# Two transformer blocks on one core: inputs and result in the order of the partitions in memory, transposes done before the launch, and the fold's scales from sums of squares

## The chip, the cores and the metric

The kernel runs on one core of a Trainium2 chip. The metric is the device time of one launch in microseconds. The engines are PE (matrix products), DVE (VectorE), ACT (ScalarE), POOL (GpSimd) and SP (which here only issues transfers). "PEld" is PE's loading of weights, which overlaps its products. An engine name with q (SPq, ACTq) is that engine's queue of issued transfers.

## What is computed

Everything runs on `x` of 4 batches x 1024 rows x 256 columns, with a context of 4 x 77 rows x 256. Four residual parts follow one another:

```python
x = x + L0_xattn(_layernorm(x), ctx, keep_mask, Wq, bq, Wk, bk, Wv, bv, Wo, bo)   # one head, 77 keys
x = x + L0_ffn(_layernorm(x), W_r, W_k, W_v, mu_r, mu_k)
x = x + L1_xattn(_layernorm(x), ctx, ctx, add_mask, Wq, Wk, Wv, Wo)               # 16 heads of 64
x = x + L1_ffn(_layernorm(x), clip_x, clip_down, w_gate, w_up, w_down)            # 8-bit integers, 704 wide

# L0_ffn: xr and xk mix each row with the row before it
r = sigmoid(xr @ W_r.T); k = square(relu(xk @ W_k.T)); out = r * (k @ W_v.T)
# L1_xattn
q, k, v = heads(x @ Wq), heads(ctx @ Wk), heads(ctx @ Wv)
hidden = (softmax(q @ k.T / 8 + mask) @ v) @ Wo
```

## The kernel before

The 4096 rows of `x` are 32 tiles of 128 rows and stay in `x_sb`. The program has a prologue, a first stage (`steps1`, the two parts of block 0), a second (`steps3`, the 16-head attention) and a third (the integer feed-forward, which ends with its down projection and the stores). Each engine has its own function, with its work in an order written out by hand; semaphores are the only link. In `steps1` step `s` handles tile `s` in the attention (row 1271 of the code adds it to `x`), tile `s+1` in its first norm and scores, tile `s-1` in the second norm, tiles `s-2` and `s-3` in the feed-forward.

**Units.** The setup of all weights is cut into units (`unit`, `fill`, `empty`, lines 367 to 419). PE fills one of eight banks, then ACT or DVE empties it. `EARLY` units stand ahead of step -2 on PE; the others are placed by name in steps -1 to 2 and later. Units of kind "copy" are transposes against `ident` (line 1641) followed by a copy (line 830 on ACT, 1083 on DVE): the context (`ctx0`, `ctx1`), the five short vectors, `Wq0`, `Wr`, `Wk`, `Wv`, and `Wq1_0` to `Wq1_3`. The other kinds are products: K and V of block 0, `G0`/`G1` (query weights times keys), `row`, `VW`, and the `key` and `value` units of block 1.

**Fold.** For block 1 the query weights are folded into the keys and the output weights into the values, while `steps1` runs (lines 845 to 866 on ACT, 1219 to 1234 on DVE, 1760 to 1773 on PE). The results are held as pairs of f16, so they need a scale, found from bounds: the largest absolute value of each quarter of `Wk1`, `Wq1`, `Wv1` and `Wo1` (16 reductions on DVE, `weight_bounds`, line 1101, spread over steps -2 to 2) and of the context. In step 3 PE transposes the 17 bounds (line 1681), DVE takes the largest of each (1131, 1133), PE shares them over the partitions (1729), and `fold_scales` computes two powers of two in eight dependent steps on DVE (1146 to 1154). The first fold (ACT line 859) waits for them.

**Transfers.** SP issues the loads in the order of lines 542 to 563. Each weight is loaded so that partition p gets rows p and 128+p, as pieces of 1 KB (4 KB for `Wk1`, `Wq1` and `Wv1`); `x` and the result are pieces of 1 KB, one for each tile and partition. Products on PE have line 1623, whatever their stage; the prologue's 16 products against `ident` at line 1627 have no reader.

## Time and profile before

| | us |
|---|---|
| median of 3 runs | 551.45 (551.06 to 552.51) |
| the profiled execution's own time | 552.02 |
| its span, first to last instruction | 550.2 |
| PE, DVE, ACT, POOL busy | 494.8, 466.5, 379.9, 346.1 |
| addition of tile 0 to `x` after the first attention (line 1271) starts at | 22.7 |
| the same of tile 31 | 194.4 |
| down projection's first product | 515.3 |

How to read the rows below. A row of the timeline is: start, length in us, engine, code line, operation, result <- operands, sizes, and how many alike were merged; in brackets the engine's idle time before it and what ended it. A row of the windows is a stretch's length, then busy time and count for PE, PEld, DVE, ACT and POOL, then the granted clock as a share of the full one, the share of the 16 DMA engines that was busy, and GB/s. A row on issues gives the size of one transfer and the time from its issue to its landing.

### The profile page before, as it was taken

To read this page: it belongs to the slowest core of one execution; us is meant where nothing else is said; L and a number is where in the kernel's file an instruction comes from. 1 tells how busy PE (TensorE), PEld (TensorE's weight loads), DVE (VectorE), ACT (ScalarE), POOL (GpSimd) and SP (SyncE) were. 2 spreads that over 40 slices of the span, in tenths; PEclk is the share of its full clock that TensorE was granted. 3 is DMA by queue.
4 is the path that set the end of the run, shared out by engine and by line. 5 is a ranking of instruction groups with operands and counts; after the bars stand their busy time and mean duration, and the time that the engine had idled before them with its cause. 6 is when DMAs were issued, how large, how long until landed. Compare 5 with 4: busy or idle time off the path is not lost. (4 is left out here: it accounts for less than half of the span.)

```text
span 550.2 us, 11176 instructions
## 1 busy us (share of the span) xinstructions
PE 494.8 (90%) x3192; PEld 343.9 (62%) x3192; DVE 466.5 (85%) x1364; ACT 379.9 (69%) x1058; POOL 346.1 (63%) x459
## 2 busy tenths in 40 slices
PE   6988999999999987998898999999999856998395
PEld 5776777778777763565565666666666543333283
DVE  2888888999999977889897989989989746999775
ACT  2353545555655656798897888888888715999490
POOL 1123544565555543879788988998989832999230
PEclk9999999999999998899999999999999996999789
DMA  7950012022042065555878675665666642341398
GB/s 254 353 182 2 14 27 40 1 40 40 2 77 39 8 191 106 106 113 116 156 159 137 114 116 106 116 118 113 117 114 116 93 87 56 79 97 39 127 328 281
DMA packets 153263, 60.25 MB, mean 110 GB/s; under 512 B 136021, under 2 KB 148979, under 8 KB 153203
## 3 DMA queue, kind: packets, MB, share of 16 engines
q1 hardware_dynamic: 149295, 50.46, 43.0%
q0 software_dynamic: 3600, 8.91, 4.7%
q8 instruction: 26, 0.43, 0.3%
q10 hardware_dynamic: 308, 0.18, 0.2%
q14 instruction: 34, 0.28, 0.2%
HBM read 13.00 MB, written 4.19 MB: 31 GB/s over the span
## 5 line engine op out<-in xcount | busy, mean ns | idle before, releaser
L1623 PE MATMUL bank<-arena,work 128*128 128x256 f16 (+2 forms) x1536 | 216.5, 299 | 17.7 <-DMA work<-work 16.2
L1623 PEld LDWEIGHTS bank<-arena,work 128*128 128x128 f16 x1536 | 147.3, 98 | 84.5 <-issue 14.5
L1623 PE MATMUL bank<-work 128*128 128x128 f32 (+3 forms) x704 | 124.2, 324 | 2.0 <-POOL work L691 2.0
L1623 PEld LDWEIGHTS bank<-work 128*128 128x128 f32 (+1 forms) x704 | 99.0, 191 | 10.1 <-POOL work L691 3.4
L723 POOL TENSOR_TENSOR work<-work,small 128x770 f32<-128x770 f32 (+1 forms) x63 | 76.2, 1230 | 17.8 <-ACT small L984 17.4
L732 POOL TENSOR_TENSOR work<-work 128x770 f16<-128x770 f32 (+1 forms) x62 | 82.8, 1357 | 6.3 <-ACT work L979 6.1
L959 ACT ACTIVATE work<-bank,small 128x77 f32<-128x77 f32 x160 | 64.1, 413 | 1.1
L1379 DVE TENSOR_REDUCE small<-bank 128x5 f32<-128x385 f32 (+1 forms) x96 | 55.3, 577 | 9.5 <-PE bank L1623 9.3
L1206 DVE BATCH_NORM_STATS2 small<-x_sb 128x6 f32<-128x256 f32 x128 | 51.1, 417 | 1.2 <-DMA x_sb<-in_x 0.5
L979 ACT ACTIVATE work<-work 128x770 f16<-128x770 f32 (+1 forms) x64 | 46.0, 719 | 2.2 <-DVE work L1419 1.4
L1389 DVE TENSOR_TENSOR work<-bank,small 128x385 f32<-128x385 f32 x64 | 38.3, 598 | 6.4
L715 POOL TENSOR_TENSOR x_sb<-x_sb,sdrow 128x256 f32<-128x256 f32 x32 | 23.3, 728 | 31.6 <-DVE sdrow L1266 31.6
L968 ACT ACTIVATE work<-work,small 128x385 f32<-128x385 f32 x64 | 41.5, 649 | 0.5 <-DVE work L1389 0.4
L1397 DVE TENSOR_REDUCE small<-work 128x5 f32<-128x385 f32 x64 | 37.7, 590 | 4.8 <-ACT work L968 2.8
L699 POOL TENSOR_TENSOR small<-small 128x2 f32<-128x2 f32 (+1 forms) x34 | 23.1, 681 | 29.4 <-DVE small L1310 26.5
L1246 DVE SCALAR_TENSOR_TENSOR work<-work,small 128x128 f32<-128x128 f32 x128 | 36.6, 347 | 2.0 <-POOL work L685 1.4
L750 POOL TENSOR_TENSOR small<-small 128x2 f32<-128x2 f32 (+1 forms) x37 | 24.8, 671 | 17.6 <-DVE small L1456 12.8
L1539 DVE TENSOR_REDUCE small<-arena 128x1 f32<-128x512 f32 x48 | 30.1, 676 | 2.3 <-POOL arena L791 2.3
L959 ACT ACTIVATION_READ_ACCUMULATOR work<-bank,small 128x1 f32 x160 | 32.0, 200 | 0.0
L1623 PE MATMUL bank<-work,wuT 128*128 128x512 bf16 x96 | 29.5, 390 | 2.6 <-DVE arena L1534 2.6
L1623 PE MATMUL bank<-wdT,work 128*128 128x256 bf16 x192 | 24.9, 293 | 7.6 <-DMA work<-work 5.5
L1623 PE MATMUL bank<-work,wgT 128*128 128x512 bf16 x96 | 29.8, 393 | 1.2 <-DMA work<-work 0.7
(182 smaller groups left out, 886.8 us busy)
## 6 DMA issues: line engine op xcount, KB each, us to landing
work<-work POOLq DMA_DIRECT2D x15, 384.0 KB, 4.0
out_x<-x_sb SPq DMA_DIRECT2D x7, 512.0 KB, 4.2
x_sb<-in_x SPq DMA_DIRECT2D x3, 1024.0 KB, 12.7
work<-work POOLq DMA_DIRECT2D x7, 256.0 KB, 2.3
work<-work SPq DMA_TRANSPOSE x105, 3.5
xn<-xn POOLq DMA_DIRECT2D x3, 384.0 KB, 3.1
arena<-in_L_xattn_Wk SPq DMA_DIRECT2D x1, 1024.0 KB, 10.7
arena<-in_L_xattn_Wq SPq DMA_DIRECT2D x1, 1024.0 KB, 13.2
```

The source lines that it names most:

```text
L723: nc.gpsimd.tensor_tensor(part, part, rec3s[:, h0:h0 + nh].unsqueeze(2).to_broadcast([P, nh, L]), ALU.mult).then_inc(n["probs3_ready"], 1)
L732: nc.gpsimd.tensor_tensor(P16[i % 2][:, 1, cols_], es[i % 2][:, cols_], P16[i % 2][:, 0, cols_], ALU.subtract).then_inc(n["P16_ready"], 1)
L959: last = nc.scalar.activation(es[s % 2][:, h * L:(h + 1) * L], banks[3 * (s % 2)][:, h * L:(h + 1) * L], ACT.Exp, scale=unscale[:, 0:1], b ...
L968: nc.scalar.activation(part, part, ACT.Exp, scale=unscale[:, 0:1]).then_inc(n["exp3_done"], 1)
L979: nc.scalar.activation(P16[i % 2][:, 0, cols_], es[i % 2][:, cols_], ACT.Copy).then_inc(n["P16_high"], 1)
L1206: v.bn_stats(st, tile(i)).then_inc(n[tag + "_stats"], 1)
L1246: last = v.scalar_tensor_tensor(dst[:, c, :], dx[:, c, :], mu[:, c:c + 1], xT2[:, c, 0:P], ALU.mult, ALU.add)
L1379: v.tensor_reduce(mx3[:, h0:h0 + nh] if q else nmx, banks[3 * (s % 2) + q][:, 0:nh * L] .rearrange("p (h k) -> p h k", h=nh), AX.X, ALU.ma ...
L1389: v.tensor_tensor(es[s % 2][:, h0 * L:(h0 + nh) * L].rearrange("p (h k) -> p h k", h=nh), banks[3 * (s % 2) + q][:, 0:nh * L].rearrange("p ...
L1397: v.tensor_reduce(sum3[:, h0:h0 + nh], es[s % 2][:, h0 * L:(h0 + nh) * L] .rearrange("p (h k) -> p h k", h=nh), AX.X, ALU.add).then_inc(n[ ...
L1539: v.tensor_reduce(hmxv[:, g, m:m + 1], hT[:, m, bass.ds(g * GW, GW)], AX.X, ALU.max, apply_absolute_value=True).then_inc(n["hmax_ready"], 1)
L1623: return nc.tensor.matmul(o_, l, r, start=start, stop=stop)
```

## The change

The host side of `kernel()` now permutes (`laid_out`): the context arrives transposed, `Wq0`, `W_r`, `W_k`, `W_v` and `Wq1` arrive transposed, the five vectors arrive as a 128 x 10 array, and each of these and the other weights of both attentions, `x` and the result lie in memory with all that one partition holds in one run. So the "copy" units go, with their 41 transposes on PE (8 of the context, 1 of the vectors, 32 of the weights), 9 copies on ACT and 2 on DVE. `W_v` is still halved, by one ACT operation into `WvT`. `G0` and `G1` move ahead of `V0` on PE, the first two tiles of `x` are issued ahead of `Wq0`, and DVE's mask work moves behind the first norm's statistics.

The scales now come from norms. ACT squares each quarter of the four weights into `unused` with a running sum into `sumsq` (16 operations, `square`), and the context into `squares`. In step 3 PE sums both over the partitions with `ones` (3 products), DVE makes four sums, one maximum over the context's columns, and a lower limit, POOL raises the five to the power -0.5, and `fold_scales` has three dependent steps left.

```diff
+        squares = raw(NC * BL).rearrange("p (c k) -> p c k", c=NC)
+        unused = [raw(NC * HD // BQ, BF16) for _ in range(4 * BQ)]
...
-            unit(f"ctx{c}", c, c == 0, ("ctx_loaded", 16), "copy",
-                 [(rctx[0:L, b, c * P:(c + 1) * P], L, ident[0:L, 0:L]) for b in range(B)], cT[:, c, :], P, 1.0)
-        unit("vectors", 2, False, ("vectors_loaded", 80), "copy", [(vector_rows, 5 * NC, ident[0:5 * NC, 0:5 * NC])],
-             small[:, 0:5 * NC], P, 1.0)
         for c in range(NC):
             unit(f"K{c}", 4 + c, True, ("w_key0_loaded", 16), "K", c)
-        weight_T("Wq0", 3, ("w_query0_loaded", 16), rWq0, WqT0, 1.0)
+        unit("G0", 7, False, ("w_query0_loaded", 16), "G", 0)
+        unit("G1", 1, False, None, "G", 1)
...
-            load(rctx[0:L, :, :], ctx_in.rearrange("b k n -> k b n"), n0["ctx_loaded"])
-            load(Wk0s, Wk0.rearrange(two, p=P), n0["w_key0_loaded"])
-            load(rWq0, Wq0.rearrange(two, p=P), n0["w_query0_loaded"])
...
+            load(cT, ctx_T, n0["ctx_loaded"])
+            load(Wk0s, Wk0, n0["w_key0_loaded"])
             load_x(0, 2, n0["x_head_loaded"])
-            load(Wv0s, Wv0.rearrange(two, p=P), n0["w_value_out0_loaded"])
-            load(Wo0s, Wo0.rearrange(two, p=P), n0["w_value_out0_loaded"])
-            load(Wk1s, Wk1.rearrange(two, p=P), n0["w_key1_loaded"])
+            load(WqT0, Wq0_T, n0["w_query0_loaded"])
+            load(Wv0s, Wv0, n0["w_value_out0_loaded"])
+            load(Wo0s, Wo0, n0["w_value_out0_loaded"])
+            load(Wk1s, Wk1, n0["w_key1_loaded"])
...
+            load(rWv, W_v_T, s)
             load_x(2, TB, n0["x_first_loaded"])
-            load(rWq1, Wq1.rearrange(two, p=P), n0["w_query1_loaded"])
+            load(WqT1, Wq1_T, n0["w_query1_loaded"])
...
-            ov = out.rearrange("b (t p) c -> p (b t) c", p=P)
+            ov = out
...
+                    pool.wait_ge(n0["scale_steps"], 3)
+                    nc.gpsimd.tensor_tensor(inorm, norms, neghalf.to_broadcast([P, NORMS]), ALU.pow).then_inc(n0["norms_inverted"], 1)
...
-            for r, src in enumerate((mu_r, mu_k, bq0, bk0, bv0)):
-                load(vector_rows[r * NC:(r + 1) * NC, :], src.rearrange("(c p) -> c p", p=P), "vectors_loaded")
+            load(small[:, 0:5 * NC], vectors, "vectors_loaded")
...
+            act.wait_ge(n0["ctx_loaded"], 16)
+            nc.scalar.activation(squares, cT, ACT.Square, scale=1.0 / PAIR_TOP).then_inc(n0["ctx_squared"], 1)
+            for name in ("K0", "K1", "V0"):
                 empty(name)
+
+            def square(e, quarters):
+
+                name, w, scale = (("query1", WqT1, 1.0), ("value1", Wv1s, 1.0), ("key1", Wk1s, float(DH) ** -0.5), ("out1", Wo1s, 1.0))[e]
+                flat = w.rearrange("p a n -> p (a n)")
+                words = flat.shape[1] // BQ
+                act.wait_ge(n0[f"w_{name}_loaded"], 16)
+                for q in quarters:
+                    nc.scalar.activation(unused[e * BQ + q], flat[:, q * words:(q + 1) * words], ACT.Square, scale=scale,
+                                         accum_out=sumsq[:, e * BQ + q:e * BQ + q + 1]).then_inc(n0["weights_squared"], 1)
...
+                if s == -1:
+                    square(2, range(0, 2))
                 if s == 0:
-                    for name in ("Wr", "Wk", "Wv"):
-                        empty(name)
+                    act.wait_ge(n0["w_ffn0_loaded"], 48)
+                    nc.scalar.activation(WvT, rWv, ACT.Copy, scale=0.5).then_inc(n0["v_halved"], 1)
+                    square(2, range(2, BQ))
+                    square(0, range(0, 1))
...
-                    for k in range(NP // 2):
-                        empty(f"Wq1_{k}")
+                    square(0, range(1, BQ))
...
+                    square(1, range(0, BQ))
+                if s == 2:
+                    square(3, range(0, BQ))
...
-                v.tensor_reduce(bounds[0:w.shape[0], at_:at_ + 1], w, AX.X, ALU.max, apply_absolute_value=True).then_inc(bf, 1)
...
+            def masks():
+
+                dve.wait_ge(n0["mask_bias_loaded"], 32)
+                v.tensor_copy(maskf, keep_u8).then_inc(ms, 1)
+                dve.wait_ge(ms, NC + 1)
+                v.tensor_scalar(mask16, maskf, float(D) ** -0.5, None, ALU.mult).then_inc(ms, 1)
+                v.tensor_scalar(maskneg, maskf, -1.0, -MASKED, ALU.add, ALU.mult).then_inc(ms, 1)
+
+            def largest_norms():
+
+                dve.wait_ge(n0["norms_shared"], 1)
+                v.tensor_reduce(norms[:, 0:4], banks[7][:, BL:BL + 4 * BQ].rearrange("p (e q) -> p e q", e=4), AX.X, ALU.add)\
+                    .then_inc(sc, 1)
+                v.tensor_reduce(norms[:, 4:5], banks[7][:, 0:BL], AX.X, ALU.max).then_inc(sc, 1)
+                dve.wait_ge(sc, 2)
+                v.tensor_scalar(norms, norms, TINY, None, ALU.max).then_inc(sc, 1)
...
-                schain(v.tensor_reduce(boundsa[:, 0:4], shared[:, 0:4 * BQ].rearrange("p (e q) -> p e q", e=4), AX.X, ALU.max))
-                schain(v.tensor_copy(boundsa[:, 4:5], shared[:, 4 * BQ:NB]))
-                schain(v.tensor_tensor(btmp, boundsa[:, 0:2], boundsa[:, 2:4], ALU.mult))
-                schain(v.tensor_scalar(btmp, btmp, boundsa[:, 4:5], TINY, ALU.mult, ALU.max))
-                schain(v.reciprocal(scales, btmp))
-                schain(v.tensor_scalar(btmp[:, 0:1], scales[:, 0:1], PAIR_TOP * DH ** 0.5 / (DH * D), SCALE_TOP,
-                                       ALU.mult, ALU.min))
-                schain(v.tensor_scalar(btmp[:, 1:2], scales[:, 1:2], PAIR_TOP / (DH * D), SCALE_TOP, ALU.mult, ALU.min))
+                dve.wait_ge(n0["norms_inverted"], 1)
+                schain(v.tensor_tensor(btmp, inorm[:, 0:2], inorm[:, 2:4], ALU.mult))
+                schain(v.tensor_scalar(btmp, btmp, inorm[:, 4:5], SCALE_TOP, ALU.mult, ALU.min))
                 schain(v.tensor_scalar(scales.bitcast(I32), btmp.bitcast(I32), EXPONENT, None, ALU.bitwise_and))
                 assert scn[0] == FOLD_SCALES
...
-                    weight_bounds(12, 16)
...
+            steps1(step, {FIRST1: masks, NT - 1: first_norm3, NT + 1: second_norm3})
...
-                if kind == "copy":
-                    at_ = 0
-                    for src, w, idn in units[u][1]:
-                        last = nc.tensor.transpose(bank[0:src.shape[1], at_:at_ + w], src, idn)
-                        at_ += w
-                elif kind in ("K", "V"):
+                if kind in ("K", "V"):
                     if name == "K0":
-                        for c in range(NC):
-                            pe.wait_ge(*emptied(unit_at[f"ctx{c}"]))
+                        pe.wait_ge(n0["ctx_loaded"], 16)
...
-                    pe.wait_ge(n0["bounds_found"], NB + 1)
-                    nc.tensor.transpose(banks[7][0:NB, 0:P], bounds, ident[:, :]).then_inc(n0["bounds_transposed"], 1)
+                    pe.wait_ge(n0["ctx_squared"], 1)
+                    for c in range(NC):
+                        mm(banks[7][:, 0:BL], ones[:, :], squares[:, c, :], c == 0, c == NC - 1)
+                    pe.wait_ge(n0["weights_squared"], 4 * BQ)
+                    mm(banks[7][:, BL:BL + 4 * BQ], ones[:, :], sumsq, True, True).then_inc(n0["norms_shared"], 1)
...
-                    for name in ("VW3", "Wr", "Wk", "Wv"):
-                        fill(name)
-                if s == 1:
-                    for k in range(NP // 2):
-                        fill(f"Wq1_{k}")
+                    fill("VW3")
                 if s == 2:
                     fill("value2")
-                if s == 3:
-                    pe.wait_ge(n0["bounds_maxed"], 2)
-                    mm(banks[7][:, 2 * P:2 * P + NB], ones[0:NB, :], spread[0:NB, 0:NB], True, True).then_inc(n0["bounds_shared"], 1)
...
+def laid_out(np, inputs):
+
+    P_ = 128
+
+    def chunks(a):
+        rows, n = a.shape
+        return a.reshape(rows // P_, P_, n).transpose(1, 0, 2)
+
+    given = {k: np.asarray(v) for k, v in inputs.items()}
+    ctx = given["ctx_1024"]
+    vectors = np.stack([given[k] for k in ("L0_ffn_mu_r", "L0_ffn_mu_k", "L0_xattn_bq", "L0_xattn_bk", "L0_xattn_bv")])
+    laid = {"x": chunks(given["x"].reshape(-1, given["x"].shape[2])), "ctx_T": chunks(ctx.reshape(-1, ctx.shape[2]).T),
+            "keep_mask": given["mask_BxS2_bk0"], "add_mask": given["mask_Bx1x1xS2_ff0"],
+            "vectors": vectors.reshape(-1, P_).T, "Wq0_T": chunks(given["L0_xattn_Wq"].T)}
+    for name, key in (("Wk0", "L0_xattn_Wk"), ("Wv0", "L0_xattn_Wv"), ("Wo0", "L0_xattn_Wo")):
+        laid[name] = chunks(given[key])
+    laid["bo0"] = given["L0_xattn_bo"]
+    for name, key in (("W_r_T", "L0_ffn_W_r"), ("W_k_T", "L0_ffn_W_k"), ("W_v_T", "L0_ffn_W_v"), ("Wq1_T", "L1_xattn_Wq")):
+        laid[name] = chunks(given[key].T)
+    for name, key in (("Wk1", "L1_xattn_Wk"), ("Wv1", "L1_xattn_Wv"), ("Wo1", "L1_xattn_Wo")):
+        laid[name] = chunks(given[key])
+    for name in ("clip_x", "clip_down", "w_gate", "w_up", "w_down"):
+        laid[name] = given["L1_ffn_" + name]
+    return {k: np.ascontiguousarray(v) for k, v in laid.items()}
...
+    return _np.ascontiguousarray(r.results[0]["out_x"].transpose(1, 0, 2)).reshape(inputs["x"].shape)
```

The order of ACT in steps -1 to 1 before. `L882` is the copy of the transposed first norm, `L830` the copies of transposed weights (`Wr`, `Wk`, `Wv`, then `Wq1`), `L911` the exponential of a tile's scores, `L832` key units, `L872` the copy of the transposed probabilities.

```order
L839 ACTIVATE arena<-bank,small 128x308
L911 ACTIVATE work,small<-work,small 128x77
L832 ACTIVATE arena<-bank 128x308
L872 ACTIVATE work<-bank 77x128
L882 ACTIVATE work<-bank 128x256
L830 ACTIVATE work<-bank 128x512 x3
L911 ACTIVATE work,small<-work,small 128x77
L832 ACTIVATE arena<-bank 128x308 x2
L872 ACTIVATE work<-bank 77x128
```

The same stretch of ACT after the change. `L829` are the squares, `L876` the halving of `W_v`; `L868`, `L900`, `L807`, `L858` answer to 882, 911, 832, 872.

```order
L829 ACTIVATE arena,small<-arena 128x512 x2
L900 ACTIVATE work,small<-work,small 128x77
L807 ACTIVATE arena<-bank 128x308
L858 ACTIVATE work<-bank 77x128
L868 ACTIVATE work<-bank 128x256
L876 ACTIVATE work<-arena 128x512
L829 ACTIVATE arena,small<-arena 128x512 x3
L900 ACTIVATE work,small<-work,small 128x77
```

Three copies between a norm's copy and the exponential have become one copy and three squares, and two squares stand ahead of the exponential of tile 0.

PE's prologue before: 1627 the idle products, 1641 transposes, 1623 the products of units, 1714 the transposes of the first norm.

```order
L1627 MATMUL bank<-ident 128x128 x16
L1641 MATMUL bank<-ident,arena 128x77 x8
L1641 MATMUL bank<-ident,arena 128x10
L1623 MATMUL bank<-work,arena 128x308 x4
L1641 MATMUL bank<-ident,arena 128x128 x4
L1623 MATMUL bank<-work,arena 128x308 x2
L1623 MATMUL bank<-arena 128x308 x6
L1714 MATMUL bank<-ident,work 128x128 x2
```

PE's prologue after, with 1576, 1572 and 1662 in the places of 1627, 1623 and 1714.

```order
L1576 MATMUL bank<-ident 128x128 x16
L1572 MATMUL bank<-work,arena 128x308 x4
L1572 MATMUL bank<-arena 128x308 x4
L1572 MATMUL bank<-work,arena 128x308 x2
L1572 MATMUL bank<-arena 128x308 x2
L1662 MATMUL bank<-ident,work 128x128 x2
```

The transposes are gone, and four of the six products of `G0`, `G1` and `row` now stand ahead of `V0`'s two.

## Rows read from the trace of the kernel before

**Rows 1.** Windows: steps 0 to 2, step 3, and the steady steps

```profile
20.00:40.00 20.00, 19.87 (x116) 15.70 (x115) 15.74 (x52) 10.96 (x31) 4.16 (x8) 1.00 0.79 259
40.00:50.00 10.00, 6.00 (x34) 4.29 (x34) 8.05 (x29) 2.13 (x6) 2.13 (x4) 1.00 0.01 2
100.00:195.00 95.00, 95.00 (x598) 75.00 (x597) 93.89 (x358) 56.20 (x184) 53.52 (x96) 1.00 0.18 35
```

**Rows 2.** Timeline: PE in the prologue

```profile
2.25 3.67 PE L1627 MATMUL bank<-ident 128*128 128x128 f32 x16 [2.25 <-POOL identb L673]
...
7.61 2.31 PE L1623 MATMUL bank<-work,arena 128*128 128x308 f32 x8 [0.51 <-DVE small L1083]
...
11.91 1.30 PE L1623 MATMUL bank<-work,arena 128*128 128x308 f32 x4 [1.55 <-DMA arena<-in_L_xattn_Wo]
...
13.05 3.27 PE L1623 MATMUL bank<-arena 128*128 128x308 f32 x12
...
16.16 0.38 PE L1714 MATMUL bank<-ident,work 128*128 128x128 f32 x2
```

**Rows 3.** Issues of transfers: the loads that the first steps wait for

```profile
arena<-in_L_xattn_Wq SPq DMA_DIRECT2D x1, 1024.0 KB, 13.2
...
x_sb<-in_x SPq DMA_DIRECT2D x1, 768.0 KB, 10.6
...
arena<-in_L_xattn_Wq SPq DMA_DIRECT2D x1, 256.0 KB, 7.8
...
arena<-in_L_xattn_Wo SPq DMA_DIRECT2D x1, 256.0 KB, 8.6
```

**Rows 4.** Timeline: transposes, copies and the exponential in steps 0, 1

```profile
23.60 1.47 PE L1641 MATMUL bank<-ident,arena 128*128 128x128 f32 x12
...
26.42 0.36 ACT L911 ACTIVATE work<-work,small 128x77 f32<-128x77 f32 x1 [0.60 <-DVE small L1304]
...
30.20 2.08 ACT L830 ACTIVATE arena<-bank 128x512 f32<-128x512 f32 x4
```

**Rows 5.** Timeline: ACT with running sums and copies from SBUF, later stage

```profile
301.78 0.42 ACT L959 ACTIVATE work<-bank,small 128x77 f32<-128x77 f32 x1
...
302.19 0.41 ACT L959 ACTIVATE work<-bank,small 128x77 f32<-128x77 f32 x1
...
303.76 0.85 ACT L979 ACTIVATE work<-work 128x770 f16<-128x770 f32 x1
...
305.00 0.59 ACT L979 ACTIVATE work<-work 128x462 f16<-128x462 f32 x1
```

**Rows 6.** Timeline: steps 2 and 3, up to the first fold

```profile
34.25 0.26 ACT L872 ACTIVATE work<-bank 77x128 f32<-77x128 f32 x1
...
39.25 2.45 DVE L1101 TENSOR_REDUCE small<-xn 128x1 f32<-128x512 f32 x4
...
41.84 0.27 PE L1681 MATMUL bank<-ident,small 128*17 128x128 f32 x1 [1.98 <-DVE small L1101]
...
42.47 0.23 DVE L1133 TENSOR_SCALAR spread<-ident,small 17x17 f32<-17x17 f32 x1
...
45.29 0.18 DVE L1146 TENSOR_REDUCE small<-bank 128x4 f32<-128x16 f32 x1
...
47.02 0.17 DVE L1154 TENSOR_SCALAR small<-small 128x2 int32<-128x2 int32 x1
...
47.66 0.93 ACT L859 ACTIVATE arena<-bank,small 128x308 f16<-128x308 f32 x2 [2.04 <-DVE small L1154]
```

**Rows 7.** Transfers of two stretches, 9 to 12 and 29 to 33 us

```profile
DMA packets 612, 1.20 MB, mean 398 GB/s; under 512 B 39, under 2 KB 414, under 8 KB 612
...
DMA packets 1376, 1.40 MB, mean 349 GB/s; under 512 B 19, under 2 KB 1375, under 8 KB 1375
```

**Rows 8.** The last chain from 505 us, and the transfer queue from 515 us

```profile
538.07 6.11 DMA work<-work
...
q1 hardware_dynamic: 4240, 4.19, 34.2%
```

147 lines of the change are left out of this document (34 added, 113 removed).

## The prediction

> **What bounds the kernel, and where to look.** I read the page first: no engine is full over the span, so what counts is who waits for whom in each stage. The change touches four places: the prologue, steps 0 to 3 of the first stage, the size of the pieces in which data move, and the stores at the end. So I then read the windows of the first stage. In steps 0 to 2 PE is busy 19.87 of 20.00 us and ACT 10.96; in step 3 PE falls to 6.00 of 10.00; in the steady steps PE and DVE (93.89 of 95.00) are both full [rows 1]. The steady steps keep every instruction and their order, so the first stage is a chain that starts when step 4 can start: what steps -2 to 3 gain or lose moves everything behind them by the same amount. Then I read the timeline engine by engine from 0 to 50 us, and last the final chain with the transfer queue.
>
> **The prologue on PE.** Before, PE ends its idle products at 5.92, transposes the context and the vectors, starts K0 at 7.61 after waiting for DVE's copy, transposes Wq0, stands still until 11.91 for the landing of Wo0, and does V0 and then G0, G1 and row (12 records in 3.27 us, 1.1 us a unit) until 16.3, when the first norm's transposes start at 16.16 [rows 2]. After: the context is needed as it lands, which in the trace is before 5.9, so K0 starts at 5.9 and K1 is done at 5.9 + 2.3 = 8.2; ACT empties it by 8.8. G0 needs Wq0. It landed 7.8 us after its issue at 1.7, at 9.5 [rows 3]; it is now one place later in the queue but its pieces are half as many, and I keep 9.5. G0 and G1 then take 9.5 to 11.7, and V0 follows without a stop at 11.8, since Wo0 lands 8.6 us after its issue at 3.2 [rows 3]. V0 and row take 2.2 us, so the norm's transposes start at 14.05 instead of 16.16: **-2.1 us**. DVE must have the norm by then. The first tiles of x landed at about 10.4; two statistics, the mask work and the norm take about 2.2 us behind that, so it is ready at 12.6, and G0 and G1 are emptied by 13.5. DVE's reductions, which stood in between, are gone. If Wq0, Wo0 and x land earlier the prologue gains up to another 0.8; if the swap costs Wq0 its full place (0.5 us) it loses that.
>
> DVE also waits for the next six tiles of x, which land 10.6 us after their issue at 8.4 [rows 3], at 19.0. Before, this cost nothing worth having; shifted by 2.1 us DVE now stands for 2 us there, with the emptying of VW0 and the norm of tile 1 behind it. They end at 19.8 and 20.2. PE wants them at 19.9 and 20.4, so this new wait is just covered.
>
> **Steps 0 to 2: PE gets lighter, ACT heavier.** PE loses 12 transposes in step 0 (1.47 us) [rows 4] and 16 in step 1. ACT loses seven copies of 128x512, 2.08 us for four [rows 4] or 0.52 each, 3.6 in all; it gains 14 of the 16 squares here, and one halving. DVE loses its reductions, 2.45 us for the last four [rows 6].
>
> What does a square with a running sum cost? The trace has no such form at 512 columns. An ACT copy from SBUF took 0.59 us at 462 columns and 0.85 at 770 [rows 5], which gives 0.63 at 512. Exponentials with a running sum follow one another every 0.41 us where one lasts 0.42, the read of the sum included [rows 5]: the read hides in the overlap. I take 0.65 us a square. The bounds are 0.52 (the spacing of the copies) and 0.85 (the copy of 770 columns).
>
> With 0.65, ACT's work between 20 and 40 us goes from 10.96 to 10.96 - 3.6 + 14 x 0.65 + 0.6 = 17.0 us. ACT therefore sets these steps. Its row, from the copy of tile 1's transposed norm at 20.8 (2.1 earlier than before):
> - Step 0: 0.35 for that copy, 0.55 for the halving, three squares 1.95. The exponential of tile 1 starts at 23.65, where it was 26.42 [rows 4]: -2.8, though PE alone would allow -3.6.
> - Step 1: the exponential, two keys, the copy of the probabilities, key3, then 0.7 us of copies from 26.6 and three squares 1.95. Exponential of tile 2 at 29.25, -3.2. Then key4, value0 and four squares (2.6): ACT reaches step 2's copy of the probabilities at 33.1, where it was 34.25 [rows 6]: only -1.15. Here ACT holds PE, whose attention product waits for that copy.
> - Step 2: the other products follow by PE's and DVE's old durations, exponential of tile 3 at 37.6, four squares, the last done at 40.7. The tanh and the next copy stand behind them.
>
> **Step 3.** Before, PE waited 1.98 us for DVE's reductions and transposed the bounds at 41.84 [rows 6]. After, PE does the two products of the context's squares while ACT still squares, and the product of the sums at 40.75, so the shared norms are there at 41.05, which is 1.1 before the bounds' transpose was read. DVE's part is longer: a sum of 16 columns (0.18 [rows 6] for the like), a maximum over 308 columns of PSUM (about 0.45) and one small operation against two that ended at 42.7 [rows 6]; it ends at 41.95. So the mixing starts 0.65 us earlier than before. POOL's power is issued at 41.95 and takes 0.7, done before DVE wants it at 44.5. Behind POOL's new wait stands only its copy of two columns, which needs the mixing at 43.1 anyway. Then the scales: eight dependent steps from 45.29 to 47.19 [rows 6] become three of 0.19 from 44.5 to 45.1. That is -2.1 us at the last of them, and ACT's first fold, at 47.66 before [rows 6], comes by 2.1 us earlier with all behind it. **Sum of the front: -2.1 us.** It is the same number as the prologue's by chance: steps 0 and 1 gain 1.1 more, step 1's and 2's squares give back 2.5, the shorter chain of scales gains 1.4.
>
> The bounds of a square move this: 14 squares at 0.85 are 2.8 us dearer and the front ends at +0.7; at 0.52 ACT gives 1.8 back, but PE is then next, and I count 1.0, so -3.1.
>
> **The pieces of the transfers.** At 29 to 33 us, with pieces of 1 KB, the loads ran at 349 GB/s; at 9 to 12 us, with pieces of 4 KB mixed in, at 398 [rows 7]. Taking 4 KB's share out of that (198 pieces, 0.81 MB, in the time the 1 KB ones leave) gives 411 GB/s, 15% less time. The stores go from 1 KB to 4 KB pieces. The hardware queue's 4.19 MB took 34.2% of 36 us, 12.3 us [rows 8], 1.54 us for each store of 512 KB; at the ratio 349/411 it is 1.31. The last widening of integers is issued at 538.07 and takes 6.11 us to land, and PE waits for it [rows 8]. Before it the queue is long: the last five stores and widenings are issued every 1.5 us, faster than the engines move them. Five stores are issued ahead of it into the full stretch and share the engines with it: 5 x 0.23 = **-1.15 us**. The last stores, of 2 KB pieces, give 0.1 more. Bounds: nothing (stores need not gain as loads do) and -1.8.
>
> The Trainium skill (DMA: Bandwidth & Descriptors, Why small descriptors are slow) puts the loss at about 3 cycles a packet beside one cycle for 32 bytes. By that an estimate for 4 KB against 1 KB is 131/140, 6% less time instead of 15%, and the tail would gain 0.5 us in place of 1.15; the trace's two stretches speak for more, but they are loads.
>
> **Sum.** 552.02 - 2.1 - 1.15 - 0.1 = 548.67 for an execution like the profiled one, whose own time lies 0.57 above the median of 551.45. Predicted median: **548.1 us**.
>
> **Rivals.**
> - *Squares dearer.* ACT's squares take 0.80 us or more, because the read of the sum does not hide or the source is SBUF. For: the operation is not in the trace. Against: [rows 5]. 14 x 0.15 = 2.1: the front gains nothing, 550.2.
> - *Stores as before.* The writes do not profit from longer pieces, or the queue's time is the widenings'. For: only loads show the ratio. Front alone: 552.02 - 2.1 - 0.57 = 549.3.
> - *Loads much earlier.* Between 5 and 8 us the transfer engines are half idle although loads are queued; if the many short pieces cause that, everything lands 1 us or more earlier, the prologue gains 0.8 and the tail its full 1.8: 546.7.
> - *Slower: ScalarE stands for Wq1.* In step 0 the third square waits for Wq1, ahead of tile 1's exponential, on which PE's whole step 1 hangs; the old kernel needed Wq1 only in step 1. It landed 13.2 us after its issue at 9.0, at 22.2 [rows 3], and ACT gets there at 23.0. Each microsecond of landing behind 23.0 is a microsecond of the kernel. If whole rows of 8 KB, one for each partition, spread worse over the memory and load at 250 GB/s instead of 350, it lands near 28 and all else slips too: -3.35 + 5 and about 0.7 for the prologue, 553.8. From 27.9 on the kernel is over 0.3% slower. Against: the 4 KB rows are the fast ones [rows 7].
>
> The skill's same page (Latency and other measured facts) tells of lower bandwidth where partitions lie at pitches of large powers of two. By that x and the result, now at a pitch of 32 KB, could suffer; its losses begin above 512 KB, so it adds nothing to the last rival's chance. No row here shows it.
>
> **How the numbers follow.** The forecast 0.60, squares dearer 0.13, stores as before 0.12, loads earlier 0.07, slower 0.08. The forecast's own range is 546.8 to 549.5. The range from 545.5 to 551.0 takes in the first three rivals and leaves out part of the slower one and the ends of the bounds. A measurement of this kernel tells about 0.3% from no change, 1.65 us, so faster is below 549.8: the forecast but for 0.04, four fifths of the second rival, all of the third, 0.72. Same: the dearer squares and what is left, 0.20. Slower: 0.08.
>
> **What would show it.** PE's first norm transposes near 14 us; ACT nearly without idle time from 20.8 to 40.7 with squares every 0.65 us; PE waiting in step 1 to 2 for ACT's copy of the probabilities; the product of the sums near 40.8; the first fold near 45.5; the addition of tile 31 (194.4 before) at 192.3; the last widening landing in about 5 us. It is wrong if squares are spaced by 0.8, if ACT stands for Wq1, or if the difference at the end is not the one at step 4.

## The result, and the profile after

The kernel after takes **545.69 us** (median of 4 runs, 544.10 to 546.50), the kernel before on the same chip 551.98 (551.06 to 554.02): 0.9877 of it, with a 95% interval from 0.9845 to 0.9909. That is 6.3 us less, where 3.35 were forecast. The time lies in the range, at its lower edge, but the gain is almost twice the forecast. The profiled execution took 546.50 us with a span of 544.7 (before 552.02 and 550.2), so the two traces differ by 5.5 us, and I look for these first.

The windows of the front (columns: stretch, length, busy time and records of PE, PE's loads, DVE, ACT and POOL, granted clock, share of the DMA engines, GB/s), beside [rows 1]:

```profile
20.00:40.00 20.00, 16.96 (x87) 12.16 (x86) 9.03 (x37) 15.52 (x51) 4.17 (x8) 1.00 0.57 233
40.00:50.00 10.00, 8.25 (x44) 5.73 (x43) 9.05 (x36) 3.94 (x12) 4.21 (x7) 1.00 0.00 0
```

PE is no longer full in steps 0 to 2 and ACT has risen from 10.96 to 15.52 us of 20. From 40 to 50 us PE is busy 8.25 us and not 6.00: step 3's standing still has shrunk and step 4 has begun.

PE's timeline of the kernel after, the prologue as in [rows 2] and then its waits up to step 3:

```profile
5.72 3.32 PE L1572 MATMUL bank<-work,arena 128*128 128x308 f32 x8
9.75 2.31 PE L1572 MATMUL bank<-arena 128*128 128x308 f32 x8 [0.70 <-ACT arena L814]
11.89 1.20 PE L1572 MATMUL bank<-work,arena 128*128 128x308 f32 x4
12.93 1.20 PE L1572 MATMUL bank<-arena 128*128 128x308 f32 x4
13.97 0.38 PE L1662 MATMUL bank<-ident,work 128*128 128x128 f32 x2
...
32.50 0.70 PE L1572 MATMUL bank<-work 77*128 77x256 f32 x2 [1.85 <-ACT work L858]
...
39.56 0.40 PE L1572 MATMUL bank<-small,ones 128*128 128x16 f32 x2 [0.72 <-ACT arena L829]
```

The first transposes of a norm start at 13.97; they stood at 16.16. PE's long waits are now for ACT: 1.85 us for the copy of the probabilities in step 2, 0.72 for the last square. ACT's timeline, the squares of step 1, that copy, and the first fold:

```profile
30.35 0.62 ACT L829 ACTIVATE arena<-xn 128x512 bf16<-128x512 f32 x1
30.87 0.19 ACT L829 ACTIVATION_READ_ACCUMULATOR arena<-xn 128x1 f32 x1
30.97 0.62 ACT L829 ACTIVATE arena<-xn 128x512 bf16<-128x512 f32 x1
31.48 0.19 ACT L829 ACTIVATION_READ_ACCUMULATOR arena<-xn 128x1 f32 x1
31.58 0.61 ACT L829 ACTIVATE arena<-xn 128x512 bf16<-128x512 f32 x1
32.10 0.19 ACT L829 ACTIVATION_READ_ACCUMULATOR arena<-xn 128x1 f32 x1
32.19 0.26 ACT L858 ACTIVATE work<-bank 77x128 f32<-77x128 f32 x1
...
44.57 0.93 ACT L845 ACTIVATE arena<-bank,small 128x308 f16<-128x308 f32 x2 [0.86 <-issue]
```

A square lasts 0.62 us and its read 0.19, yet squares start every 0.61 us: the read hides. The copy of the probabilities stands at 32.19 (before 34.25 [rows 6]) and the first fold at 44.57 (before 47.66 [rows 6]): **3.1 us of the 5.5**. The addition of tile 31 follows at 191.3 (before 194.4), so the steady steps keep it, as expected.

The next 262 us give back or add little (the scale of x at 453.1 against 457.0: 3.9 us by then; the scale of h at 510.3 against 513.8: 3.5). The other **2.0 us** come in the last stage, from the scale of h to the end: 34.4 us against 36.4. The last chain and the transfer queues from 509 us of the kernel after, beside [rows 8]:

```profile
532.97 4.54 DMA work<-work
...
q1 hardware_dynamic: 1296, 4.19, 29.5%
```

The stores' 4.19 MB now go in 1296 pieces and take 29.5% of 36 us, 10.6 us instead of 12.3, 1.33 for each: what I had foreseen for the queue. It looks as though the step on the stores were right. The experiments did not bear it out.

PE's timeline in the first 10 us behind the scale of h shows where the 2 us arise. Before (scale at 513.8), then after (scale at 510.3):

```profile
518.50 1.66 PE L1623 MATMUL bank<-wdT,work 128*128 128x256 bf16 x12 [0.45 <-DMA work<-work]
522.97 4.78 PE L1623 MATMUL bank<-wdT,work 128*128 128x256 bf16 x30 [2.81 <-DMA work<-work]
```

```profile
514.99 2.20 PE L1572 MATMUL bank<-wdT,work 128*128 128x256 bf16 x12 [0.44 <-DMA work<-work]
517.39 5.41 PE L1572 MATMUL bank<-wdT,work 128*128 128x256 bf16 x48 [0.19 <-DMA work<-work]
```

Before, PE stands 2.81 us for a widening, until 9.2 us behind the scale; after, until 7.1. The first stores are issued at 522.12 and 519.05, and their first packets move at 523.1 and 519.9, behind the end of the wait in both. So no piece of a store can have held that widening back.

### The profile page after: what moved, and what is told of

The parts are those of the page before. It is cut to its first block, busy times and chain, and to the rows that moved or that the text cites. A ratio compares the mean times of both kernels' runs of the same rounds, so it can differ in the third digit from the quotient of the medians.

```text
span 544.7 us, 11095 instructions
## 1 busy us (share of the span) xinstructions
PE 490.4 (90%) x3154; PEld 339.3 (62%) x3154; DVE 455.8 (84%) x1340; ACT 386.7 (71%) x1083; POOL 348.1 (64%) x460
## 3 DMA queue, kind: packets, MB, share of 16 engines
HBM read 13.00 MB, written 4.19 MB: 32 GB/s over the span
## 4 chain that ended last, share of the span: by engine, by line
PE 23%; DVE 8%; DMA 6%; POOL 5%; issue 5%; ACT 4%; SPq 1%; DVEq 0%; POOLq 0%; ACTq 0%
PE bank L1572 23%; DMA work<-work 6%; DVE small L1488 3%; POOL work L711 2%; DVE arena L1483 1%; POOL work L702 1%; ACT work L951 1%; DVE work L1464 1%; POOL small L729 1%; POOL work L785 1%; ACT work L1037 1%; DVE work L1531 1%; SPq L579 1%; ACT work L971 1%; ACT xn L1030 0%
## 5 line engine op out<-in xcount | busy, mean ns | idle before, releaser
L1346 DVE TENSOR_REDUCE small<-work 128x5 f32<-128x385 f32 x64 | 37.7, 590 | 5.0 <-ACT work L960 3.1
L729 POOL TENSOR_TENSOR small<-small 128x2 f32<-128x2 f32 (+1 forms) x37 | 24.9, 674 | 14.9 <-DVE small L1405 10.7
L660 POOL TENSOR_TENSOR work<-work 128x256 f32<-128x256 f32 x32 | 19.6, 614 | 17.4 <-ACT work L883 17.4
```

The lines of the kernel that those rows point to most:

```text
L1346: v.tensor_reduce(sum3[:, h0:h0 + nh], es[s % 2][:, h0 * L:(h0 + nh) * L] .rearrange("p (h k) -> p h k", h=nh), AX.X, ALU.add).then_inc(n[ ...
```

## The experiments

All were timed in five rounds beside the kernel before on the same chip. Four profiles by their stages help to read them (us; the first fold, the length from the first fold to tile 31, from there to the scale of x, from that to the scale of h, and from that to the end):

```
                       first fold  to tile 31  to x   to h   last
before                    47.7       146.7    262.6   56.8   36.4
after                     44.6       146.7    261.8   57.2   34.4
e1, after again           44.1       146.8    260.1   56.7   33.7
e12, after, third time    44.4       146.7    261.6   56.5   34.9
```

**First: is it the pieces of the transfers?** e1 is the kernel after again; e2 takes back the order of the result alone, e3 gives the kernel before the new order of the result alone, e4 gives it the new order of weights and x alone (nothing transposed).

```diff
 e2 (after)    -            ov = out
               +            ov = out.rearrange("b (t p) c -> p (b t) c", p=P)
 e3 (before)   -            ov = out.rearrange("b (t p) c -> p (b t) c", p=P)
               +            ov = out
 e4 (before)   -   ..., Wq0.rearrange(two, p=P)    and so for ten others and x
               +   ..., Wq0
```

> The changed kernel once more, as the yardstick of this chip. Theory A (the gain is -3.1 us at the front, about -2 us in the down projection by longer store pieces, and a middle that wanders from execution to execution): about 546, 5.5 to 6.0 us under before, addition of tile 31 again 3.1 us earlier. Rival B (the wandering middle made part of the measured gain): nearer to 3.5 us under before.

> The changed kernel, but the result is stored in the order of the rows, in pieces of 1 KB as before. Theory A: the front is untouched (-3.1 us), and the down projection gives back 1.9 us: 547.7. Theory of the prediction: it gives back 1.25 us: 547.0. Rival C (the down projection's gain does not come from the stores): no more than 0.3 us slower than the changed kernel.

> The kernel before with nothing changed but the result's order in memory, so that each store moves pieces of 4 KB. Theory A: 1.9 us faster than before, all of it behind the last chunk of the feed-forward, the last widening landing earlier. Prediction: 1.25 us. Rival C: within 0.3 us of before.

> The kernel before, but the weights of both attentions and of the first feed-forward and x are loaded from memory in the order of the partitions (pieces of 2 to 8 KB), not transposed, so that all transposes, bounds and orders stay. Theory A: Wo0 lands up to 1.5 us earlier, but PE then meets Wq0 and the copies: 0.5 to 1.2 us faster than before. Rival D (much of the front's gain is the loads): 2 us faster or more. Prediction as written: 0.3 to 0.8.

Measured: e1 545.62 us, 0.9896 of before [0.9873, 0.9919]; e2 546.10, 0.9888 [0.9858, 0.9917]; e3 551.36, 1.0002 [0.9978, 1.0025]; e4 551.74, 0.9999 [0.9981, 1.0018]. Neither the longer pieces of the stores nor those of the loads show in the time, taken away or added. The last stage was 34.5 us in e2, with stores of 1 KB, and 35.2 in e3 with stores of 4 KB. The step on the stores has fallen at its size: e2 is no slower than e1, and e3's middle is no gain at all, though its interval reaches to a gain of 1.2 us, just under the forecast. The rival that the stores gain nothing is what the time supports. Two things stay: the front gains more than 2.1, and something else makes the last stage shorter.

**Second: what holds the widening?** In the trace of before a single transfer stands out among the widenings. The queues of before from 520 to 522 us, then of e3 from 518.5 to 520.5 (packets, MB, share of 16 engines):

```profile
q0 software_dynamic: 287, 0.79, 114.5%
q8 instruction: 1, 0.02, 3.0%
```

```profile
q0 software_dynamic: 258, 0.74, 105.6%
q8 instruction: 1, 0.02, 4.6%
```

It is a piece of program code of 16 KB, and it keeps one engine for 3.0% of 16 x 2 us, 1.0 us, or 1.5 in e3, where a packet of a widening takes 0.14. If a widening is spread over all the engines and lands when the last of them is through (inferred, the trace names no engine), one such stop delays the whole of it. A stop of 1.0 us is short for a wait of 2.81, but it isn't all. In before the three slowest packets of these widenings come directly behind the piece, at 521.5, 521.8 and 522.1 us, and take 0.35, 0.40 and 0.24 us; e3 and e4 have the same three there. From the start of the piece to the end of the third it is 1.8 us.

In before the piece comes 6.8 us behind the scale of h, in e3 6.2, in e4 5.7; in the kernel after at 11.6, e1 10.7, e2 11.4. The page has 26 such pieces before and 25 after, for 6384 records of PE before (loads and products) and 6308 after: one for about 250 instructions of PE. The Trainium skill (Runtime: NRT & Kernel Launch, Instruction fetch mechanics) says that an engine's program is refilled in blocks of 16 KiB, 256 instructions, through a DMA queue of its sequencer; by that rule, the size and the count here agree. It holds the cost of a fetch to be mostly hidden. For PE's own issue the trace agrees: from 100 to 195 us PE is busy 95.00 of 95.00 us [rows 1] with five fetches beside it. What a fetch costs the transfer beside it is another matter.

The transposes that the change takes from PE at 10 to 25 us would thus move the pieces of its code 500 us later. e5 to e7 put instructions of no use into PE's program:

```diff
 e5  -  for _ in range(WARM):                  # 16 -> 12 of the warming products
     +  for _ in range(12):
            nc.tensor.transpose(banks[7][:, 0:P], ident[:, :], ident[:, :])
     +  for _ in range(44):
     +      mm(banks[7][:, 0:1], identb[:, :], identb[:, 0:1], True, True)
 e6  as e5, and 40 more ahead of share_max(n["xmax_spread"], ...)
 e7  before, with 44 at the start (12 warming products) and 48 ahead of share_max
```

> The kernel after, with 40 more small products of one column (bf16) among TensorE's warming products, which are cut from 16 to 12 at the start: nothing of the work changes, but TensorE's program is again as long as before's in front of the last stage. Theory A (the piece of code that is fetched in 16 KB for each 256 instructions of TensorE falls into the transfers of the last stage: in before, in the variant of before with another order of the result and in that with other loads at 6.8 us behind the scale of h, in three profiles of after at 8 to 11.5 us, and the first widenings land 2 us later for it): the fetch comes at about 6.8 us behind the scale, PE's wait for the widening ends at about 9.1 us behind it and not at 7.1, the last stage is 35.5 to 36.4 us long and not 34 to 34.5, and the kernel takes 547.3 us (+1.7 beside after's 545.6). Theory B (the last stage is shorter for another reason): last stage 34 to 34.5, 545.6 us.

> As the run before, with 40 further small products in the wait for the scale of x: 80 more in all. Theory A: the code fetch moves some 40 products further ahead, to about 2 to 5 us behind the scale of h, where the transfers are few or begin; the wait ends at about 7.1 us, the last stage is 34 us long, and the kernel takes 545.6 us, as after. Theory B: 545.6 as well, so only together with the run before does it tell; if small products themselves cost, this one is the slowest of the three.

> The kernel before, with 88 more small products of one column (40 at the start, 48 in the wait for the scale of x), so that TensorE's program stands to the 256 instructions of a code fetch as after's does. Theory A: the fetch leaves the first widenings, PE waits until 7.1 us and not 9.1 behind the scale of h, the last stage is 34.4 us and not 36.4 long, and the kernel takes 549.8 us (before 551.6). Theory B: 551.6 or, if small products cost, more.

Measured: e5 552.68 us, 1.0016 [0.9994, 1.0039]; e6 550.15, 0.9965 [0.9951, 0.9978]; e7 549.07, 0.9949 [0.9928, 0.9970]. e7 is the striking one: 88 products of no use make the kernel before 2.8 us faster, its piece of code comes at 15.1 us behind the scale of h, PE's wait ends at 7.1, the last stage is 34.7. But e5 lost all of the gain, which the piece alone (at 6.1 us, wait ended at 8.8, last stage 34.9 where I had forecast 35.5 to 36.4) doesn't explain, and e6 lost some 4 us without it. I had overlooked the price of the shorter warming: the first fold came at 47.7 in e5 and 45.7 in e6, where the kernel after has 44.1 to 44.6. That is 3.1 to 3.6 and 1.1 to 1.6 us; the rest of both losses is open. PE's prologue in e5:

```profile
2.25 2.82 PE L1576 MATMUL bank<-ident 128*128 128x128 f32 x12 [2.25 <-POOL identb L648]
4.87 1.35 PE L1572 MATMUL bank<-identb 128*128 128x1 bf16 x44
6.08 4.45 PE L1572 MATMUL bank<-work,arena 128*128 128x308 f32 x8
11.24 2.31 PE L1572 MATMUL bank<-arena 128*128 128x308 f32 x8 [0.70 <-ACT arena L814]
```

The eight products of K0 and K1 take 4.45 us, 3.32 in the kernel after: the granted clock rose to its upper level of 2.4 GHz only at 10.9 us (after 7.9). It fell again to 1.2 GHz from 34.8 to 38.2 us. So e9 and e13 keep the warming whole and put the products where PE stands for about 4 us anyway:

```diff
 e9   +  for _ in range(40):      (e13: 34; e14: before, with 88)
      +      mm(banks[7][:, 0:1], identb[:, :], identb[:, 0:1], True, True)
         share_max(n["xmax_spread"], n["xmax_steps"])
```

> The kernel after with 40 small products of one column in TensorE's wait for the scale of x, where PE stands for some 4 us, and nothing at the start (all 16 warming products stay). Theory A (code fetch among the widenings of the last stage): the front stays as after's (first fold at 44 to 45 us), the fetch comes 6 to 7 us behind the scale of h, the last stage is 35 to 36.4 us long and not 33.7 to 34.4, and the kernel takes 547.3 us where after takes 545.6 to 546. Theory E (what cost in the earlier run with 40 products was the shorter warming: TensorE's clock rose at 10.9 us and not at 7.9, and fell once more at 34.8): with the warming whole it takes after's time, 545.6 to 546.

> The kernel after with 34 small products of one column in TensorE's wait for the scale of x, so that the piece of TensorE's code comes among the first widenings of the last stage, as in before. Theory A (that piece holds back the widening that is on its DMA engine, and with it PE and the next widenings): last stage 35.2 to 36.4 us, wait for the widening ended 8.7 to 9.2 us behind the scale of h, and 1.0 to 1.8 us more than after on the same chip. Theory B (only the trace of single executions shows it, the time doesn't): within 0.5 us of after on the same chip.

> The kernel before with 88 small products in TensorE's wait for the scale of x and nothing changed at the start, so that the code piece leaves the first widenings. Theory A: last stage 34.2 to 34.8 us and not 35.2 to 36.4, the kernel 1.0 to 2.5 us faster than before. Theory B: no difference, or up to 1 us slower, as 88 products of some 30 ns take 2.7 us of a wait of 3.9.

> The kernel after, unchanged, on the same chip as the three that follow: the measure for them. All theories: 0.988 to 0.990 of before, 545.6 to 546.5 us, first fold at 44 to 45 us, last stage 33.7 to 34.5 us.

Measured: e9 547.01 us, 0.9903 [0.9869, 0.9938]; on another chip e12 545.99, 0.9863 [0.9827, 0.9899], e13 546.56, 0.9875 [0.9840, 0.9911], and e14 550.54, 0.9955 [0.9935, 0.9975]. In e9's trace the forecast for the last stage held. The queue of code from 515 to 517 us (scale of h at 510.0), and PE's wait:

```profile
q8 instruction: 1, 0.02, 3.4%
```

```profile
518.70 4.54 PE L1572 MATMUL bank<-wdT,work 128*128 128x256 bf16 x40 [1.23 <-DMA work<-work]
```

The piece comes at 5.8 us, the wait ends at 8.7, the last stage is 35.4 us. The forecast for the front, a first fold at 44 to 45 us, missed: it came at 45.9, as told below. e13 missed its mark: with 34 products the piece came at 8.8 us, when the first widenings had landed, and the last stage was 33.9; so it says nothing on the theory but that 34 products cost nothing clear of noise.

Over all seventeen profiles of this case (before, after, e1 to e15) the rule has no exception: in the five with a piece at 5.7 to 6.8 us (before, e3, e4, e5, e9) PE's wait ends 8.7 to 9.2 us behind the scale of h, and in the other twelve at 7.2 or earlier. In the time, e7 and e14 show the gain for the kernel before, both intervals clear of 1. For the kernel after, e9 lies above the three runs of after by 1 to 1.4 us, but on other chips and with overlapping intervals, and its profile lost as much in the front: not shown there.

In the length of the last stage the split is less clean: 34.9 to 36.4 us in the five, 33.7 to 35.2 in the twelve. PE stands behind later pieces as well: 2.08 us in the kernel after, three us behind the piece at 11.6, and 2.63 in e7. What differs is what the early wait leaves behind. Windows of six us, from 9.2 us behind the scale of h, before and then after:

```profile
523.00:529.00 6.00, 6.00 (x43) 4.87 (x44) 2.77 (x7) 6.00 (x5) 1.58 (x3) 0.77 0.73 249
519.50:525.50 6.00, 3.92 (x37) 3.31 (x35) 4.97 (x12) 4.57 (x4) 1.85 (x4) 1.00 1.07 387
```

ScalarE had waited 2.89 us for the same widening and is now full (6.00 of 6.00), the next widenings are issued behind it, and the transfer engines are busy at 0.73. In the five they are busy at 0.72 to 0.84 in the six us just behind the wait; in after, e2, e7 and e14, at the same place, at 1.02 to 1.12. Behind the later waits, from 524.9 in after and from 530.8 in e7, with stores under way by then, it is 0.96 and 0.95. So the early wait leaves the transfers idle and the later ones hardly do. That this is why only the early one lengthens the stage is argued from these rows.

The stores are not out of it altogether. Among the five, before and e4 with stores of 1 KB took 36.4 and 36.2 us, and their last widening landed in 6.11 and 5.92; e3, e5 and e9 with 4 KB took 35.2, 34.9 and 35.4, and landed it in 5.26, 5.24 and 5.91. In the other twelve the pieces make no such difference (34.5, 34.7 and 34.8 with 1 KB, 33.7 to 35.2 with 4 KB). So the longer stores may be worth up to 1 us where the code falls early. In the time e3 shows 0.1 us slower, give or take 1.3, which can't tell. How the 2.0 us divide between the two is therefore not settled; that the place of the code alone is enough, e7 and e14 show with the old stores. Their gains of 2.8 and 2.5 us in the time are even larger than what their last stages of 34.7 and 34.8 explain, and that difference is open too.

**Third: what is the front worth, and to whom?** e8 takes the norms back alone: VectorE's 17 row sums, their transpose and the chain of eight steps return, squares and powers go. e10 does the 8 squares of Wv1 and Wo1 twice.

```diff
 e8   -  square(...), squares of the context, POOL's power, 3 steps of scales
      +  v.tensor_reduce(bounds[:, i:i + 1], ..., apply_absolute_value=True), x17
      +  transpose of bounds, maximum, product with ones, 8 steps of scales
 e10  +  if e % 2:
      +      nc.scalar.activation(unused2[e // 2 * BQ + q], flat[...], ACT.Square,
      +                           scale=scale, accum_out=amax[...])
```

> The kernel after with the weights' scales worked out as before: the largest absolute row sums of 17 pieces by VectorE, their transpose and maximum, and the chain of eight steps; the 8 squares and the powers are left out. TensorE's program is as long as after's. Theory A (of the front's gain of 3.1 us, 2.1 come from the transposes of the context that are gone and about 1.0 from the norms, which take VectorE's 17 pieces and half the chain away and put 5 us of squares on ScalarE): first fold about 1 us later than after's, 546.6 us. Rival C (the squares on ScalarE cost in steps 0 to 2 all that the shorter chain gives, and the gain is of the transposes alone): first fold as after's, 545.6 us. Rival D (VectorE was what bounded steps 0 to 3, and the norms carry most of the gain): first fold 2 to 3 us later, 548 us.

> The kernel after with the 8 squares of Wv1 and Wo1 done twice, the second time into other memory: 8 more of 0.61 us on ScalarE, at the end of step 1 and in step 2. Theory A (ScalarE sets the pace of steps 1 to 3, as the wait of 1.85 us for its copy of the probabilities in step 2 and that of 0.72 us for the last square say): first fold 3 to 4.9 us later, 549 to 550.5 us. Rival (the front is TensorE's and VectorE's, and ScalarE's squares lie beside it): first fold at most 1 us later, 546 us.

e8 took 548.84 us, 0.9939 [0.9916, 0.9962]. Against the kernel after (0.9863 to 0.9896 in three comparisons) the bounds cost 2.4 to 4.2 us; against before, all the rest of the change gives 3.4 us. The first of the two is a comparison across chips. Its first fold came at 46.6, 2.0 to 2.5 later than in after, e1 and e12, where I had expected 1.0. PE's timeline in e8, step 3:

```profile
40.45 0.27 PE L1642 MATMUL bank<-ident,small 128*17 128x128 f32 x1 [1.98 <-DVE small L1065]
40.57 0.30 PE L1646 MATMUL bank<-ident,work 128*77 128x128 f32 x1
40.71 2.72 PE L1588 MATMUL bank<-work 128*128 128x256 f32 x6
43.23 0.63 PE L1668 MATMUL bank<-ident,work 128*128 128x128 f32 x2
```

PE stands 1.98 us for VectorE's sums, and then six products take 2.72 us that took 1.50 in after: the granted clock is at its lower level from 40.9 to 44.3. The wait costs a second time, through the clock. The windows of e3 at the same place, before and in such a fall (granted clock is the third number from the end), and those of before, which was spared:

```profile
46.30:49.70 3.40, 1.73 (x9) 0.88 (x8) 2.27 (x11) 1.41 (x4) 0.61 (x2) 1.00 0.01 2
49.70:53.10 3.40, 3.40 (x9) 2.35 (x9) 2.62 (x12) 1.59 (x6) 0.88 (x2) 0.50 0.00 0
```

```profile
46.30:49.70 3.40, 1.73 (x13) 1.20 (x11) 2.17 (x10) 1.20 (x3) 0.69 (x2) 1.00 0.03 7
49.70:53.10 3.40, 3.40 (x17) 2.09 (x13) 3.26 (x18) 1.80 (x6) 0.89 (x2) 1.00 0.00 0
```

PE was busy for 1.73 of 3.40 us in both, and e3's clock then fell: full at PE, 9 records instead of 17. Four of the five profiles of before and its variants have such a fall between 42 and 54 us (e3, e4, e7, e14; before itself has none). Where it lies behind the first fold, the way from there to tile 31 is 148.0 to 148.1 us and not 146.7, 1.3 to 1.4 us; in e4 it lies ahead of it, and the first fold comes at 48.5 where its fellows have 47.1 to 47.7. The profiled execution of before, on which my sum was made, was spared. Of the four profiles of the kernel after and e2 none has one. But e9 and e13 have the kernel after's first stage unchanged, and both have a fall from about 32.7 to 36.2 us, just behind PE's new wait for the copy of the probabilities; e13 has a second from 43.0 to 46.4. PE in e9, where the four products of the second line take 1.20 us in after:

```profile
32.12 0.71 PE L1572 MATMUL bank<-work 77*128 77x256 f32 x2 [1.85 <-ACT work L858]
33.48 2.26 PE L1572 MATMUL bank<-work,xn 128*128 128x308 f32 x4
```

Their first folds came at 45.9 and 44.9 instead of 44.1 to 44.6. So the change takes away a wait of 1.98 us that brought the clock down and puts in one of 1.85 that sometimes does: a fall before 54 us in two of six profiles with that front, against three of four with before's (before, e3, e4 and e14).

e10 took 552.79 us, 1.0003 [0.9983, 1.0022]: by the ratios about 6 to 8 us more than after, where 8 x 0.61 = 4.9 were put in. PE's waits for ACT in e10:

```profile
34.49 1.22 PE L1576 MATMUL bank<-work 77*128 77x256 f32 x2 [4.29 <-ACT work L862]
...
45.56 0.61 PE L1576 MATMUL bank<-small,ones 128*128 128x16 f32 x2 [3.17 <-ACT arena L833]
```

The two waits grew from 1.85 and 0.72 us by 2.4 each, the 4.9 put in. Behind both the clock fell (34.3 to 37.7 and 44.5 to 51.4 us), and the first fold came at 50.5, 5.9 later. ScalarE does set the pace of steps 1 to 3, and each microsecond of wait there costs more than one.

**Last: can ScalarE's order be better?** e11, and e15 the same kernel beside e12, put two squares more into step -1, where ScalarE waits, one ahead of xT1's copy in step 0, fewer ahead of the copy of the probabilities, and the rest into step 2.

```diff
 s == -1:  +  square(2, range(2, BQ))          behind the exponential
 s == 0:   +  square(0, range(0, 1))           ahead of the copy of xT1
           -  square(2, range(2, BQ)); square(0, range(0, 1))
           +  square(0, range(1, 2))
 s == 1:   -  square(0, range(1, BQ))
           +  square(0, range(2, BQ))
           -  square(1, range(0, BQ))          behind the exponential
           +  square(1, range(0, 1))
 s == 2:   +  square(1, range(1, 2))           ahead of the copy of xT1
           +  square(1, range(2, BQ))          behind the exponential, ahead of square(3, ...)
```

> The kernel after with its 16 squares placed elsewhere in ScalarE's order: two more in the first step where it waits, one ahead of the copy of xT1 in step 0, fewer ahead of the exponentials of steps 1 and 2 and of the copy of the probabilities in step 2, the rest at the end. If ScalarE's order is what makes PE wait 1.85 us in step 2, that wait shrinks to under 0.8, the first fold comes up to 1 us earlier, and the kernel takes 544.8 us; if not, 545.6 us, as after; and if TensorE, now less busy late, falls to its lower clock there, up to 1.5 us more.

> The kernel after with its 16 squares spread over ScalarE's waits, on the same chip as after. If the wait of 1.85 us for the copy of the probabilities, which the spreading takes away, was worth what the first fold showed (0.3 to 0.8 us earlier), it is 0.3 to 1 us faster than after; if PE's later wait for the last square gives it back, the same within 0.3.

e11 took 545.31 us, 0.9858 [0.9830, 0.9886]; e15 544.72, 0.9849 [0.9814, 0.9883], beside e12's 545.99, 0.9863. Both have the lowest ratios of the case, but the 0.8 us between the ratios of e15 and e12 are within the intervals. The first fold came at 43.8 and 42.9, and in both the wait of 1.85 us is gone; the wait for the last square has grown from 0.72 to 1.95 in both. In e11:

```profile
38.78 0.40 PE L1576 MATMUL bank<-small,ones 128*128 128x16 f32 x2 [1.95 <-ACT arena L826]
```

The squares must all be done by then: moving them takes a wait from one place and gives most of it back at another.

## Why the prediction was half right

The forecast of 3.35 us was 2.1 for the front and 1.25 for the stores. The front gave 3.1 us in the first pair of traces, the stores nothing that the time shows, and the last stage 2.0 us, for which the sum had no term. The steps, in order:
- **Prologue -2.1: right.** The norm's transposes came at 13.97, forecast 14.05. The way there was another: PE waited 0.70 us for ACT's emptying of K and not for Wq0, and K0 and K1 took 3.32 us and not 2.3, since part of them ran at the lower clock. The two errors met.
- **Steps 0 to 2: the mechanism was right, the size off by 1.2 us.** ScalarE took over the pace. Squares are spaced by 0.61 us, not 0.65. The exponentials of tiles 1, 2 and 3 came at 23.39, 28.54 and 36.61 (forecast 23.65, 29.25, 37.6), the copy of the probabilities at 32.19 (33.1), the product of the sums at 39.56 (40.75). Of the 1.2 us at step 3, 14 squares with 0.04 each make 0.6; the rest are copies and gaps that I had set a little too long. e10 shows how this is passed on.
- **Step 3: right in length by luck**, 5.0 us from the product of the sums to the first fold, forecast 4.8. The mixing started at 40.67 (41.95). POOL's power took 1.34 us and not 0.7, but lay beside the mixing. The three steps of scales took 1.3 us and not 0.6:

```profile
42.77 0.48 DVE L1236 SCALAR_TENSOR_TENSOR x_sb<-bank,small,x_sb 128x256 f32<-128x256 f32 x1
43.16 0.51 DVE L1117 TENSOR_TENSOR small<-small 128x2 f32<-128x2 f32 x1
43.71 0.23 DVE L1118 TENSOR_SCALAR small<-small 128x2 f32<-128x2 f32 x1
43.97 0.51 DVE L1119 TENSOR_SCALAR small<-small 128x2 int32<-128x2 int32 x1
```

  The first fold at 44.57 is 1.0 earlier than forecast: 1.2 from the row above, less 0.2 net in this step. The scales took 0.7 too long, but the fold followed 0.09 us behind them, not 0.45.
- **Stores -1.15, and -0.1 for the last: wrong.** This is the step that failed. The queue did what the step says, 0.21 us less for each store, but e2 and e3 find nothing of it in the time; a queue's shorter time was taken for the kernel's. That the last widening landed in 4.54 us instead of 6.11 fitted my story; that the stage's 2 us were already gained before the first store moved did not. The working has a slip besides: by its own method 0.81 MB in the time that the 1 KB pieces leave is about 427 GB/s and not 411, which would have made the term -1.4.
- **Missing: 1.6 to 2 us of the last stage.** The part of it that is shown comes from the place of a piece of PE's code among the widenings, which I did not look for: e7 and e14 show it in the time, and the traces of e5 and e9, where the wait came back with it.
- **Missing: the clock.** The wait for the bounds in step 3 often brought a clock fall, worth 1.3 to 1.4 us where it happens, and my base did not have it. The change makes such falls rarer, and its own wait behind the squares brings some back. It may be why the medians differ by 6.3 us and the traces by 5.5; the timed executions have no trace to show it.

Put together from the means of the profiles (before, e3, e4 against after, e1, e2, e12): front 3.4 us, first fold to tile 31 0.4, the long middle 0.5 (its scatter is 3 us, so this is no finding), last stage 1.6: 5.9 us after 0.1 lost before the scale of h. With e14 on one side and e9 and e13 on the other the front is 2.9 and not 3.4, as their falls come in. Of the rivals, the dearer squares (550.2) and the wait for Wq1 (553.8) did not occur, the loads that land much earlier did (Wq0 landed 6.5 us after its issue instead of 7.8), but e4 shows nothing of it in the time.

What stays open: how the 3.4 us that e8 still gains divide between the transposes and the place of the code, since taking transposes away does both; how the last stage's gain divides between that place and the stores; and whether e15's order is really better than the kernel after's.

## What to carry to other kernels

Where an engine's program is streamed in during the run, a change at its start moves each later fetch of code; ask which transfer burst a fetch now falls into, and test it by adding instructions of no use before crediting a gain in a late stage to the change's purpose. Where a queue gets shorter, look whether the gain was already there before its first transfer. When a change takes a wait of TensorE away or puts one in, count what the clock does behind it as well, and don't take one profiled execution as the base without looking at where its clock fell.
